# Turning blocks 3 and 4 one step later, and feeding block 3's first rotation from SBUF

## The edit

Block 3 is turned behind step 7 instead of step 6, block 4 behind step 15 instead of step 14, and the copies, stores and projections that go with them move along. Step 9, the first rotation of block 3 (`FROM_CHIP`), multiplies with `emb_t` directly instead of a copy that went through DRAM; its operand load is left out, it is a run of its own, and the turn that writes over that buffer next waits for its product.

```diff
--- before.py
+++ after.py
@@ -76,6 +76,7 @@
 EARLY = [[(0, 1), (1, 2), (2, 3)], [(0, 1), (1, 2), (2, 3), (3, 4)], [(0, 1), (1, 2), (2, 4)],
          [(0, 2), (2, 4)]]
 EARLY_STEPS = len(EARLY)
+FROM_CHIP = STEPS.index(("rot", 3, 0))
 
 
 
@@ -97,8 +98,8 @@
 
 
 GATE_AFTER = 16
-place_block(0, 3, 6)
-place_block(0, 4, 14)
+place_block(0, 3, 7)
+place_block(0, 4, 15)
 beside(BESIDE_DVE, GATE_AFTER - 1, "gate", 0)
 for stage in range(4):
     beside(BESIDE_PE, GATE_AFTER + stage, "gate", stage)
@@ -137,7 +138,7 @@
     while n < NB * NSTEP:
         count = 1
         while (n + count) % NSTEP and STEPS[(n + count) % NSTEP][:2] == STEPS[n % NSTEP][:2] \
-                and n + count - 1 not in work_beside:
+                and n + count - 1 not in work_beside and FROM_CHIP not in (n, n + count):
             count += 1
         if count > 2 and count % 2:
             count -= 1
@@ -178,7 +179,8 @@
 def operand_count(n):
 
 
-    return sum(16 for m in range(EARLY_STEPS, n + 1) if m % 2 == n % 2 and STEPS[m % NSTEP][0] == "rot")
+    return sum(16 for m in range(EARLY_STEPS, n + 1)
+               if m % 2 == n % 2 and STEPS[m % NSTEP][0] == "rot" and m != FROM_CHIP)
 
 
 def build(nc, x_in, xt_in, emb_in, sen_w_in, sen_b_in, wb_in, w0_in, w12_in, w3_in, b3_in, affine_in, y_out):
@@ -509,7 +511,7 @@
                 def body(i, s):
                     sp.wait_ge(w_lo_ready, n0 + i - 1)
                     weights(n0 + i, n0, s, i)
-                    if kind == "rot":
+                    if kind == "rot" and n0 != FROM_CHIP:
                         sp.wait_ge(feat_ready, n0 + i - 1)
                         sp.wait_ge(v_stored[J], 16 * (br + 1))
                         operands(br, J, k0 + i, s)
@@ -562,8 +564,8 @@
                 act.wait_ge(embt_ps_ready, m + 1)
                 if m >= 2:
                     o = m - 2
-                    if o < 3:
-                        act.wait_ge(feat_ready, (1, 3, 4)[o])
+                    if o <= 3:
+                        act.wait_ge(feat_ready, (1, 3, 4, FROM_CHIP + 1)[o])
                     act.wait_ge(v_stored[o % BLOCKS], 16 * (o // BLOCKS + 1))
                     act.wait_ge(proj_ps_ready, o + 1)
                 act.activation(emb_t[0:R, m % 2, :], emb_ps[m % 2][0:R, :], ACT.Copy).then_inc(embt_ready, 1)
@@ -825,7 +827,7 @@
                     a = a[:, :, SLOTS * j:SLOTS * j + w].unsqueeze(3).to_broadcast([P, BT, w, CHANNELS])
                     dve.tensor_tensor(rows, rows, a, ALU.mult).then_inc(gated, 1)
 
-            def product(br, kind, J, s, T, R):
+            def product(br, kind, J, s, T, R, from_chip):
 
                 dst = feat[0:R, s, 0:T, :]
                 if kind == "diag":
@@ -839,7 +841,8 @@
                     b = opB[:, s, 0:2, :].unsqueeze(2).to_broadcast([P, 2, 2, BATCH])
                 else:
                     a = proj_t[:, br, 0:J, :]
-                    b = opB[:, s, 0:1, :].to_broadcast([P, T, BATCH])
+                    b = emb_t[:, J % 2, :].unsqueeze(1) if from_chip else opB[:, s, 0:1, :]
+                    b = b.to_broadcast([P, T, BATCH])
                 dve.tensor_tensor(dst, a, b, ALU.mult).then_inc(feat_ready, 1)
 
 
@@ -941,14 +944,16 @@
                     dve.wait_ge(proj_ready, br * BLOCKS + J)
 
                 def body(i, s):
-                    if kind == "rot":
+                    if n0 == FROM_CHIP:
+                        dve.wait_ge(embt_ready, J + 1)
+                    elif kind == "rot":
                         dve.wait_ge(op_in[s], op_arrived(n0, i, s))
                     else:
                         dve.wait_ge(diag_in, diag_count(n0))
                         if (br, J) == (0, 1):
                             dve.wait_ge(v_stored[0], 16)
                             dve.wait_ge(p_stored[0], 16)
-                    product(br, kind, J, s, T, R)
+                    product(br, kind, J, s, T, R, n0 == FROM_CHIP)
                     dve.wait_ge(w_hi_ready, n0 + i + 1)
                     dve.tensor_tensor(w_lo[0:R, s, 0:T, :], w_raw[0:R, s, 0:T, :],
                                       w_hi[0:R, s, 0:T, :].bitcast(fp32), ALU.subtract).then_inc(w_lo_ready, 1)
```

## What the kernel has to compute

```python
xe = emb[x + OFFSETS[None, :]]                  # 512 x 39 fields x 16 channels
z = jnp.max(xe, axis=2)
a = relu(relu(z @ sen_w1.T + sen_b1) @ sen_w2.T + sen_b2)
x_sen = a[:, :, None] * xe
x_con = concatenate([bilinear_all(xe, Wb1), bilinear_all(x_sen, Wb2)], axis=1)
h = x_con                                       # 512 x (2 * 741 * 16)
for w, b, g, be in three_layers:                # 400 wide each
    h = relu(bn(h @ w.T + b, g, be))
return h @ mw3.T + mb3
```

## Where the time went without the edit

| | |
|---|---|
| time, median of 3 runs (lowest to highest) | 497.41 us (496.92 to 501.34) |
| profiled execution, its own time and span | 497.72 us, 495.9 us |
| TensorE busy | 481.5 us (97%) |
| VectorE, ScalarE, GpSimd busy | 350.0, 215.6, 121.3 us |
| GpSimd gathers (`rows_b`) on the chain that ended last | 15% of the span |

### Profiler output for the unedited kernel

How to read it: one execution, slowest core, us unless ns; L and a number is a source line. 1 busy time by engine, 2 the same in 40 slices (tenths; PEclk the granted TensorE clock), 3 DMA queues, 4 the chain that set the end, 5 groups by cost and what they waited for, 6 DMA issues and landing times.

```text
span 495.9 us, 6598 instructions
## 1 busy us (share of the span) xinstructions
PE 481.5 (97%) x2610; PEld 455.5 (92%) x2612; DVE 350.0 (71%) x326; ACT 215.6 (43%) x206; POOL 121.3 (24%) x102
## 2 busy tenths in 40 slices
PE   8999999599999999999999999999999999999997
PEld 5899999499999999999899999999999999999762
DVE  6788887337778875866649667768778785671565
ACT  5874535034334533434444524453334524250564
POOL 7777888788830000000000000000000000000230
PEclk9999999899999999999999999999999999999999
DMA  8267888245485554237798887334864552310000
GB/s 212 78 202 243 284 241 267 58 140 168 147 266 159 185 172 158 89 130 234 232 348 279 252 190 240 125 102 141 257 190 146 191 168 87 128 48 1 0 2 0
DMA packets 35834, 81.33 MB, mean 164 GB/s; under 512 B 6066, under 2 KB 9660, under 8 KB 35709
## 3 DMA queue, kind: packets, MB, share of 16 engines
q1 hardware_dynamic: 29505, 73.54, 47.1%
q10 hardware_dynamic: 3616, 6.75, 3.8%
q0 software_dynamic: 2688, 0.69, 1.3%
HBM read 70.68 MB, written 6.62 MB: 156 GB/s over the span
## 4 chain that ended last, share of the span: by engine, by line
PE 70%; POOL 15%; DVE 5%; issue 4%; DMA 3%; ACT 2%; ACTq 0%; SPq 0%; DVEq 0%
POOL rows_b L546 15%; PE looked L1105 11%; PE looked L1106 11%; PE looked L1107 11%; PE distance L1105 11%; PE distance L1107 11%; PE distance L1106 10%; DMA opB<-blocks 2%; PE looked L1193 1%; DVE stats L977 1%; DVE feat_lo L956 1%; DVE w_lo L953 1%; PE looked L1036 1%; ACT w_hi L697 1%; PE distance L1193 1%
## 5 line engine op out<-in xcount | busy, mean ns | idle before, releaser
L953 DVE TENSOR_TENSOR w_lo<-w_raw,w_hi 128x1600 fp32r<-128x1600 f32 (+2 forms) x48 | 78.9, 1643 | 94.9 <-ACT w_hi L697 94.9
L697 ACT ACTIVATE w_hi<-w_raw 128x1600 fp32r<-128x1600 f32 (+2 forms) x48 | 67.0, 1395 | 156.4 <-PE distance L1107 144.4
L1105 PE MATMUL looked<-w_hi,feat_hi 128*128 128x400 f32 (+1 forms) x364 | 128.1, 352 | 1.5 <-DVE feat_lo L956 1.2
L1106 PE MATMUL looked<-w_lo,feat_hi 128*128 128x400 f32 (+1 forms) x364 | 125.8, 346 | 0.0
L1107 PE MATMUL looked<-w_hi,feat_lo 128*128 128x400 f32 (+1 forms) x364 | 125.6, 345 | 0.0
L1105 PE MATMUL distance<-w_hi,feat_hi 128*128 128x400 f32 (+1 forms) x364 | 125.1, 344 | 0.0
L1107 PE MATMUL distance<-w_hi,feat_lo 128*128 128x400 f32 (+1 forms) x364 | 125.0, 343 | 0.0
L1106 PE MATMUL distance<-w_lo,feat_hi 128*128 128x400 f32 (+1 forms) x364 | 124.4, 342 | 0.0
L546 POOL DMA_INDIRECT rows_b<-in_emb,table_row x84 | 111.6, 1328 | 25.6 <-issue 25.3
L956 DVE TENSOR_TENSOR feat_lo<-feat,feat_hi 128x2048 fp32r<-128x2048 f32 (+2 forms) x48 | 98.8, 2059 | 1.2 <-ACT feat_hi L699 1.2
L554 POOL TENSOR_TENSOR feat_lo<-feat,feat_hi 100x512 fp32r<-100x512 f32 x6 | 7.8, 1296 | 333.7 <-ACT feat L728 333.7
(11 more groups left out here) (148 smaller groups left out, 310.7 us busy)
## 6 DMA issues: line engine op xcount, KB each, us to landing
w_raw<-in_w SPq DMA_DIRECT2D x30, 800.0 KB, 4.6
w_raw<-in_w SPq DMA_DIRECT2D x20, 600.0 KB, 3.9
opB<-blocks SPq DMA_DIRECT2D x30, 256.0 KB, 4.5
opC<-blocks SPq DMA_DIRECT2D x7, 768.0 KB
opB<-blocks SPq DMA_DIRECT2D x7, 512.0 KB, 8.0
blocks<-emb_t ACTq DMA_DIRECT2D x6, 512.0 KB, 3.9
opB<-blocks SPq DMA_DIRECT2D x2, 1024.0 KB, 9.0
blocks<-proj_t ACTq DMA_DIRECT2D x7, 256.0 KB, 5.1
```

The lines of the kernel that those rows point to most:

```text
L697: act.activation(w_hi[0:R, s, 0:T, :], w_raw[0:R, s, 0:T, :], ACT.Copy).then_inc(w_hi_ready, 1)
L953: dve.tensor_tensor(w_lo[0:R, s, 0:T, :], w_raw[0:R, s, 0:T, :], w_hi[0:R, s, 0:T, :].bitcast(fp32), ALU.subtract).then_inc(w_lo_ready, 1)
L1105: pe.matmul(out, hi, w_hi[0:R, s, q, :], start=start, stop=False)
L1106: pe.matmul(out, hi, w_lo[0:R, s, q, :], start=False, stop=False)
```

## Forecast, written ahead of the run

TensorE, busy in 97% of the span, was taken to set the time; 6.05 us of waiting and 1.0 us of slow clock go, 7.0 us, so 497.4 - 7.0 = 490.4 us, range 489.0 to 493.0.

## On the chip

Run time went down by 1.6%.

The changed kernel took 490.62 us (median of 4 runs, 489.34 to 492.27), against 498.97 us (496.92 to 501.34) for the kernel before in the same comparison. The ratio is 0.9835, with a 95% interval of 0.9806 to 0.9865; applied to 498.97 us it is a gain of 8.2 us.

The account below looks back on a forecast made before the run.

Parts of the forecast that it names:

- The stop goes: At block 3's turn: TensorE's 6.05 us wait for gathered rows is covered by a four-tile step put ahead of it.
- The slow clock, put at 1.0 us: Step behind block 3's turn: 9.6 us at granted clock 0.78 and 0.72 against 8.6 us at full clock; 1.0 us goes.
- The first rotation of block 3 fits when it is fed from SBUF: Operand taken on chip about 0.6 us after the turned block is ready; product, splits, remainders fit beside a 6.5 us step.
- The second rotation's operand returns in time: Block 3's second rotation: operand through DRAM in about 6 us, ready some 0.8 us ahead of TensorE.
- The rows leave 2.6 us to spare: At block 3's turn: the moved step ends at about 100.7 us, the rows landed at 98.1 us.
- The rival that VectorE's earlier splits slow the gathers: Block 3's rows late, second rotation misses its place, TensorE stops twice for about 3 us: 497 us; no separate chance given.
- Block 4 has waited for nothing and has room: At block 4, also moved a step later: claimed no wait before and room after; no size given.
- The total: Whole kernel: 497.4 - 7.0 = 490.4 us, the rest of the span moving up whole as TensorE work without a stop.

## Review

### Why the prediction was right, and where its steps were off

The main cause of the gain is that TensorE no longer stands idle for 6.05 us, with a lower granted clock behind (means of 0.78 from 90 to 98 us and 0.72 from 98 to 104 us), while GpSimd's gathers of block 3 land. It was shown by the kernel before with that one wait taken out (block 3 made from block 2's rows): 490.14 us against 498.37 us, ratio 0.9825, as much as the whole change with 0.9835.

- **The stop goes (right).** The forecast was that the step put ahead of the turn covers the 6.05 us. In the changed kernel the stop was 0.56 us in the profiled execution, and none with block 4 turned at its old place.
- **The slow clock, put at 1.0 us (too small).** The term compared the step behind the turn, 9.6 us, with one at the full clock, 8.6 us, and left out the turn itself, which ran slow too: 1.11 us against 0.60 us. From the turn's start to the projection the kernel before took 10.70 us and the one without the wait 9.16 us, so the clock cost 1.54 us. Stop and clock are 7.6 us rather than 7.0.
- **The first rotation of block 3 fits when it is fed from SBUF (right, and needed).** With the later turn and the operand through DRAM the kernel took 496.85 us: the copy was back 6.7 us after the block was on chip, TensorE stopped 5.16 us for the first rotation, and the mean clock from 112 to 122 us was 0.83. With the operand from SBUF and the old turns it took 497.97 us, no gain. Only together do the two parts give the whole gain: the later turn alone kept about 1.9 us of it.
- **The second rotation's operand returns in time (right).** In the changed kernel its product began at 108.64 us, 6.6 us after the block was on chip, and TensorE did not stop for it.
- **"The rows leave 2.6 us to spare" (wrong as a margin).** It took the landing at 98.13 us as fixed. In the profiled execution of the changed kernel the rows landed 2.65 us later, at 100.78 us, and the margin was used up. About 2.1 us of that was there before the moved work began: the fourth last gather of block 3 started at 94.01 us instead of 91.92 us.
- **The rival that VectorE's earlier splits slow the gathers (fits the traces, but small).** With block 4 turned at its old place, the last two gathers of block 3 took 1.24 and 1.43 us beside the work that had moved up, where the kernel before, with VectorE idle, took 0.94 and 0.95 us. The last one was issued 0.7 us later, and TensorE did not stop. The second rotation did not miss its place, there or in the changed kernel.
- **"Block 4 has waited for nothing and has room" (wrong in the profiled execution).** It looked at the turn of block 4 alone. VectorE's reduction for the gate needs the same rows earlier. It was due at 145.90 us instead of 153.40 us, the last gather of block 4 ended its issue at 144.99 us instead of 141.19 us, and the reduction stood 2.89 us; TensorE stopped 1.76 us behind it. With block 4 turned at its old place (489.5 us) that issue ended at 142.86 us and the reduction did not wait, so it took both the work moved up and the late gathers.
- **The total.** 490.4 us was forecast and 490.62 us measured, but the forecast gain was 7.0 us and the measured one 8.2 us; the median of before was 498.97 us in the comparison where the sum began at 497.4 us. That the totals lie so close is in part luck: the changed kernel's four times are 489.34, 489.53, 491.7 and 492.27 us, and the median lies between the two pairs; only the longest has a trace. The clock term explains about 0.5 us of the difference in gain: stop and clock are 7.6 us, and the profiled spans of the kernel before and of the one without the wait differ by 7.7 us (495.9 and 488.2 us). That the rest is the gathers, which would lengthen the stop of the kernel before but are mostly hidden in the changed one, fits the spread of before (496.66 to 500.47 us in 16 runs, against 489.81 to 491.2 us in 4 runs without the wait), and is argued, not shown.

### What to carry to other kernels

Where an engine that works in order waits for a transfer that can't come sooner, look for a step whose inputs are ready and put it ahead of the wait; price the stop together with the whole stretch that runs at the slower clock behind it. Then follow what the moved work feeds: it has a step less of notice, and here a way of 6.7 us through DRAM would have given most of the gain back. Last, all work behind it is now due earlier, so look at each later consumer of the same slow source, not only at the one that was moved; here one of them waited 2.89 us in one execution.

### What the runs showed of the hardware

The time at which gathered rows land moved between traces by as much as a margin of 2.6 us. The last gather of block 3 ended its issue on GpSimd at 96.62 us in the kernel before (95.67 + 0.95) and at 99.27 us in the changed one; the rows landed 1.5 us after that in both. Most of the delay, about 2.1 of 2.65 us, was there before the change had acted on the gathers, and what caused it is not shown: with block 4 turned at its old place, the code up to there is the same, and from 79 to 94.4 us its gathers ran as in the kernel before. GpSimd in the changed kernel, earlier and later (start us, us, engine, line, operation, idle before and releaser):

```profile
84.62 2.45 POOL L548 DMA_INDIRECT rows_b<-in_emb,table_row  x1 [0.31 <-issue]
87.38 1.97 POOL L548 DMA_INDIRECT rows_b<-in_emb,table_row  x1 [0.30 <-issue]
...
97.08 0.94 POOL L548 DMA_INDIRECT rows_b<-in_emb,table_row  x1 [0.30 <-issue]
98.33 0.94 POOL L548 DMA_INDIRECT rows_b<-in_emb,table_row  x1 [0.30 <-issue]
```

A gather took 0.94 us to issue while VectorE stood idle (95.96 to 102.17 us), and 1.97 and 2.45 us beside VectorE's subtractions and products. The Trainium skill (SBUF — State Buffer, "Who interferes with whom") says that a VectorE instruction with two SBUF inputs contends with a GpSimd instruction that reads SBUF, and that the order of issue decides who waits. The trace agrees as far as it goes: not every overlap lengthens a gather (one took 0.94 us beside a subtraction that began at 92.82 us; the gather had begun at 92.77 us, ahead of it). The last two gathers of block 3, first in the kernel before, where VectorE was idle from 90.79 to 101.63 us, then with block 4 turned at its old place, where VectorE worked beside them (93.40 to 96.54 us):

```profile
94.42 0.94 POOL L546 DMA_INDIRECT rows_b<-in_emb,table_row  x1 [0.31 <-issue]
95.67 0.95 POOL L546 DMA_INDIRECT rows_b<-in_emb,table_row  x1 [0.30 <-issue]
```

```profile
94.39 1.24 POOL L548 DMA_INDIRECT rows_b<-in_emb,table_row  x1 [0.31 <-issue]
95.93 1.43 POOL L548 DMA_INDIRECT rows_b<-in_emb,table_row  x1 [0.30 <-issue]
```

No run changed VectorE's work alone, so the cause stays open.

The clock fell behind stops of 6.05, 5.81 and 5.16 us, to means of 0.72, 0.70 and 0.83 in the stretch in which TensorE went on. Behind the stops of 0.56, 0.79 and 1.76 us it stayed at 1.00. In the kernel before it was 0.50, the lower level of 1.2 GHz, while the block was turned, and 1.00, the level of 2.4 GHz, again from 102 us on (stretch and its length in us; busy us of TensorE, its weight loads, VectorE, ScalarE, GpSimd; granted clock; DMA share; GB/s):

```profile
98.10:99.30 1.20, 1.17 (x5) 1.18 (x6) 0.00 (x0) 0.02 (x1) 0.94 (x1) 0.50 0.07 7
102.00:106.00 4.00, 4.00 (x24) 4.00 (x23) 3.03 (x3) 0.99 (x1) 3.39 (x3) 1.00 0.58 164
```

So in these traces a short stop left the clock alone, and the stop of 6.05 us cost 1.54 us more behind it.
